# Audio tower kernel: the order of work in layers' attention, quarter products for the causal mask, shifted loads of x, and bf16 maxima in the first stage

### What does this kernel compute?

```python
# first stage: tokenizer, then attention of 16 heads of 16 over T=128 tokens, 64 rows
h = _L0_tok_ref(x, ...)                      # [64, 128, 256]
xh = layernorm(h).reshape(B, T, 16, 16)
xc = xh - mean(xh, axis=1)
corr = softmax(einsum('bthd,bThd->bhtT', xc, xc))
h = h + einsum('bhtT,bThd->bthd', corr, xh)
# then two layers on layernorm(h), each: attention, then a gated feed-forward part
def _layer(x, ...):
    h = shift_token(x)                       # columns 128..255 come from the token before, 0 for the first
    q, k, v = split(h @ wqkv)                # 8 heads of 64
    q, k = rotary_xpos(l2norm(q) * qs, l2norm(k) * ksc)
    sim = where(j > i, -max, 8 * q @ k.T)    # one window of 128: causal
    x = x + (softmax(sim) @ v) @ wo
    ...                                      # feed-forward, not touched
```

### Which lines change?

In the first stage the maxima, their transpose and the selecting matrix are bf16, and the transpose is written as a product with the bf16 identity. In layers' attention:

- the squares (ScalarE) and their sums (VectorE) come at the end of a step instead of ahead of the rotation, and the next projection waits for the squares, not for the rotation;
- GpSimd takes the power for the keys, scales the keys, and then takes the power for the queries;
- the two exponential groups of a row, and the two normalisations, run one behind the other;
- the mask is four products on quarters of the array (the quarter that is never masked is only 0 and gets none), issued before the wait for the queries and keys; the wait for the exponentials moves ahead of the product with v;
- x is loaded in two transfers, the second one token lower, so that the split into high and low parts is one instruction each and not two;
- the lower bound on the sums of squares is a tensor operand.

```diff
@@ first stage
-        sel = n.sb("sel", [P, 4, P])
-        top = n.sb("top", [P, 4, W])
-        topT = n.sb("topT", [P, P])
+        sel = n.sb("sel", [P, 4, P], BF16)
+        top = n.sb("top", [P, 4, W], BF16)
+        topT = n.sb("topT", [P, P], BF16)
...
-                        pe.transpose(ps_turn[:, 0], top[:].rearrange("p k w -> p (k w)"), c["ident"][:]
-                                     ).then_inc(s["mT_ps"], 1)
+                        pe.matmul(ps_turn[:, 0], top[:].rearrange("p k w -> p (k w)"), c["ident_b"][:], start=True,
+                                  stop=True).then_inc(s["mT_ps"], 1)
@@ SyncE, load_row
-            sp.dma_start(x[:, u % 2], xa[t - layer * ROWS]).then_inc(x_ld[u % 2], 16)
+            row = xa[t - layer * ROWS]
+            sp.dma_start(x[:, u % 2, 0:P], row[:, 0:P]).then_inc(x_ld[u % 2], 16)
+            sp.dma_start(x[1:P, u % 2, P:D], row[0:P - 1, P:D]).then_inc(x_ld[u % 2], 16)
@@ GpSimd
-                    pool.tensor_tensor(rn[:, slot], ssm[:], c["neg_half"][:], ALU.pow).then_inc(s["rn_done"], 1)
-                    need(pool, s["rn_done"], b + 1)
+                    pool.tensor_tensor(rn[:, slot, HEADS:], ssm[:, HEADS:], c["neg_half"][:, HEADS:], ALU.pow
+                                       ).then_inc(s["rn_done"], 1)
+                    need(pool, s["rn_done"], 2 * b + 1)
                     need(pool, s["roped"], b + 1)
                     kh = qk[:, slot, 1].rearrange("p (h d) -> p h d", d=HD)
                     pool.tensor_tensor(kh, kh, ...).then_inc(s["qk_done"], 1)
+                    pool.tensor_tensor(rn[:, slot, 0:HEADS], ssm[:, 0:HEADS], c["neg_half"][:, 0:HEADS], ALU.pow
+                                       ).then_inc(s["rn_done"], 1)
@@ ScalarE: on(1) moves from between exps(t, u, 0) and exps(t, u, 1) to behind the copy to oT_hi
-                    need(act, s["qk_ps"], b + 1)
+                    need(act, s["rot_b"], b + 1)
                     need(act, s["normed"], 2 * b - 1)
                     act.activation(sq[:]..., ps_qk[:]..., ACT.Square).then_inc(s["squared"], 1)
-                    act.activation(xT_hi[:, u % 2, 0], ps_x[:, 0:P], ACT.Copy).then_inc(s["xT_hi"], 1)
-                    act.activation(xT_hi[:, u % 2, 1, 1:P], ps_x[:, P:2 * P - 1], ACT.Copy).then_inc(s["xT_hi"], 1)
+                    act.activation(xT_hi[:, u % 2].rearrange("p k n -> p (k n)"), ps_x[:, 0:D], ACT.Copy
+                                   ).then_inc(s["xT_hi"], 1)
@@ VectorE: normalise(t, 0) moves behind the rotation, the sums of squares to the end of the step
-                    need(dve, s["squared"], b + 1)
+                    need(dve, s["qk_ps"], b + 1)
                     need(dve, s["roped"], b)
                     dve.tensor_tensor(rot_a[:], ps_qkh, ...)
...
+                    need(dve, s["squared"], b + 1)
+                    need(dve, s["rn_done"], 2 * b)
+                    dve.tensor_reduce(ss[:], sq[:], AX_X, ALU.add).then_inc(s["normed"], 1)
+                    need(dve, s["normed"], 2 * b + 1)
+                    dve.tensor_tensor(ssm[:], ss[:], tiny[:], ALU.max).then_inc(s["normed"], 1)
@@ TensorE, projection
-                    need(pe, s["rot_a"], b)
-                    need(pe, s["rot_b"], b)
+                    need(pe, s["squared"], b)
@@ TensorE, mask and scores
+                if on(2):
+                    need(pe, s["exp_done"], 2 * (t - 2))
                 if on(4):
                     ...                      # the products of v and ET
                 if on(2):
                     b = t - 2
+                    for r in range(2):
+                        own = slice(r * HD, (r + 1) * HD)
+                        eye, rule = c["ident_b"][own, own], c["causal"][own]
+                        pe.matmul(ps_s[0:HD, r], eye, rule.rearrange("p i n -> p (i n)"),
+                                  start=True, stop=False, skip_group_check=True)
+                        pe.matmul(ps_s[HD:P, r].rearrange("p (i n) -> p i n", n=P)[:, :, HD:P], eye, rule[:, :, 0:HD],
+                                  start=True, stop=False, skip_group_check=True)
                     need(pe, s["qT_done"], b + 1)
                     need(pe, s["kT_done"], b + 1)
-                    need(pe, s["exp_done"], 2 * b)
-                    for r in range(2):
-                        pe.matmul(ps_s[:, r], c["ident_b"][:], c["causal"][:].rearrange("p i n -> p (i n)"),
-                                  start=True, stop=False, skip_group_check=True)
```

More of the change, by code:

```diff
@@ L257, in _ @@
                                    base=0, pattern=[[-1, P]], channel_multiplier=1).then_inc(made, 1)
-                pool.affine_select(out=c["causal"][:], in_=c["causal"][:], compare_op=ALU.is_ge, fill=MASKED, base=0,
-                                   pattern=[[0, 4], [-1, P]], channel_multiplier=1).then_inc(made, 1)
+                for r in range(2):
+                    own = c["causal"][r * HD:(r + 1) * HD]
+                    pool.wait_ge(made, r + 2)
+                    pool.affine_select(out=own, in_=own, compare_op=ALU.is_ge, fill=MASKED, base=0,
+                                       pattern=[[0, 4], [-1, P]], channel_multiplier=1).then_inc(made, 1)
+                pool.wait_ge(made, 4)
                 tables.clear(pool)
@@ L549, in body @@
                         need(pe, s["outT_ready"], b - 1)
-                        pe.transpose(ps_turn[:, 0], top[:].rearrange("p k w -> p (k w)"), c["ident"][:]
-                                     ).then_inc(s["mT_ps"], 1)
+                        if isinstance(t, int) and b == 0:
+                            pe.wait_ge(made, 2)
+                        pe.matmul(ps_turn[:, 0], top[:].rearrange("p k w -> p (k w)"), c["ident_b"][:], start=True,
+                                  stop=True).then_inc(s["mT_ps"], 1)
                     if on(OUT):
@@ L787, in layers @@
         xT_lo = m.sb("xT_lo", [P, 2, KD, P], F32R)
+        tiny = m.sb("tiny", [P, 2 * HEADS])
         ss = m.sb("ss", [P, 2 * HEADS])
@@ L1019, in body @@
                     need(act, s["v_ps"], t - 1)
-                    act.activation(xT_hi[:, u % 2, 0], ps_x[:, 0:P], ACT.Copy).then_inc(s["xT_hi"], 1)
-                    act.activation(xT_hi[:, u % 2, 1, 1:P], ps_x[:, P:2 * P - 1], ACT.Copy).then_inc(s["xT_hi"], 1)
+                    act.activation(xT_hi[:, u % 2].rearrange("p k n -> p (k n)"), ps_x[:, 0:D], ACT.Copy
+                                   ).then_inc(s["xT_hi"], 1)
                 if on(3):
                     exps(t, u, 0)
-                if on(1):
-                    b = t - 1
-                    need(act, s["qk_ps"], b + 1)
[L1028 to L1031, removed]
                     exps(t, u, 1)
@@ L1049, in body @@
                     act.activation(oT_hi[:].rearrange("p k n -> p (k n)"), ps_v[:], ACT.Copy).then_inc(s["oT_hi"], 1)
+                if on(1):
+                    b = t - 1
+                    need(act, s["rot_b"], b + 1)
+                    need(act, s["normed"], 2 * b - 1)
+                    act.activation(sq[:].rearrange("p h d -> p (h d)"), ps_qk[:].rearrange("p a n -> p (a n)"),
+                                   ACT.Square).then_inc(s["squared"], 1)
                 if on(3):
@@ L1137, in body @@
                 if on(0):
-                    need(dve, s["xT_hi"], 2 * t + 2)
-                    dve.tensor_tensor(xT_lo[:, u % 2, 0], ps_x[:, 0:P], xT_hi[:, u % 2, 0].bitcast(F32), ALU.subtract
+                    need(dve, s["xT_hi"], t + 1)
+                    dve.tensor_tensor(xT_lo[:, u % 2].rearrange("p k n -> p (k n)"), ps_x[:, 0:D],
+                                      xT_hi[:, u % 2].rearrange("p k n -> p (k n)").bitcast(F32), ALU.subtract
                                       ).then_inc(s["xT_lo"], 1)
[L1141 to L1144, removed]
                 if on(1):
                     b = t - 1
-                    need(dve, s["squared"], b + 1)
+                    need(dve, s["qk_ps"], b + 1)
                     need(dve, s["roped"], b)
@@ L1157, in body @@
                 if on(3):
+                    normalise(t, 0)
                     normalise(t, 1)
@@ L1166, in body @@
                     dve.tensor_tensor(x_new[:, slot], ps_x[:, D:2 * D], x_res[:, slot], ALU.add).then_inc(s["x_done"], 1)
[L1167 to L1172, removed]
                 if on(2):
@@ L1179, in body @@
                     need(dve, s["top_done"], b + 1)
-                    need(dve, s["rn_done"], b + 1)
+                    need(dve, s["rn_done"], 2 * b + 2)
                     need(dve, s["exp_done"], 2 * b)
@@ L1299, in body @@
                 if on(0):
-                    need(pe, x_ld[u % 2], 16 * (2 * i + u // 2 + 1))
-                    need(pe, s["xT_lo"], 2 * t)
+                    need(pe, x_ld[u % 2], 32 * (2 * i + u // 2 + 1))
+                    need(pe, s["xT_lo"], t)
                     need(pe, s["x_done"], t - 5)
@@ L1311, in body @@
```

(15 more changed lines are left out.)

### What does the profiler show before the change?

The page is one execution under the profiler, slowest core; times in us unless marked ns, Lnnn a source line. Parts: engine busy times, 40 slices in busy tenths (PEclk is TensorE's granted clock), DMA queues, the critical chain, the costliest instruction groups (busy, mean ns, idle before and its releaser), DMA issues.

```text
span 2813.7 us, 68420 instructions
## 1 busy us (share of the span) xinstructions
PE 2682.4 (95%) x23682; PEld 2303.7 (82%) x23808; DVE 2019.9 (72%) x3899; ACT 1713.8 (61%) x4309; POOL 1414.7 (50%) x1337
## 2 busy tenths in 40 slices
PE   6999999968999999997999998999999999899998
PEld 5888888856888888886888886888888888788887
DVE  5666666638888888886755555888888888566664
ACT  3566666536777777775444443777777777444442
POOL 7777777659666666664100004866666666000000
PEclk9999999989999999999999999999999999999999
DMA  1011111021111111111211111111111111222221
GB/s 30 29 34 34 33 33 33 32 80 48 38 36 39 39 39 34 39 39 59 69 56 55 55 57 39 46 39 34 39 39 39 35 38 42 72 78 78 71 78 45
DMA packets 149226, 130.42 MB, mean 46 GB/s; under 512 B 23110, under 2 KB 147304, under 8 KB 149077
## 3 DMA queue, kind: packets, MB, share of 16 engines
q1 hardware_dynamic: 146773, 119.87, 14.1%
q0 software_dynamic: 2304, 8.47, 1.0%
HBM read 77.54 MB, written 50.33 MB: 45 GB/s over the span
## 4 chain that ended last, share of the span: by engine, by line
PE 70%; SPq 2%; DVE 2%; issue 2%; ACT 1%; DMA 0%; POOL 0%; DVEq 0%; ACTq 0%; POOLq 0%
PE const_banks L1292 6%; PE const_banks L1281 6%; PE const_banks L1283 6%; PE const_banks L1294 6%; PE const_banks L1282 6%; PE const_banks L1293 6%; PE const_banks L1375 5%; PE const_banks L1360 4%; PE const_banks L1385 4%; PE const_banks L1348 4%; PE const_banks L1404 3%; PE const_banks L1405 3%; PE const_banks L1406 3%; PE const_banks L1337 2%; PE const_banks L1336 2%; PE const_banks L1335 2%
## 5 line engine op out<-in xcount | busy, mean ns | idle before, releaser
L943 POOL TENSOR_TENSOR attn_qk<-attn_rot_a,attn_rot_b 128x1024 f32<-128x1024 f32 x128 | 364.3, 2846 | 448.3 <-PE const_banks L1348 368.5
L1007 ACT ACTIVATE attn_E<-const_banks,attn_nbias,attn_rn 128x128 f32<-128x128 f32 x1024 | 456.1, 470 | 17.4 <-DVE attn_nbias L1182 17.2
L949 POOL TENSOR_TENSOR attn_rn<-attn_ssm,const_neg_half 128x16 f32<-128x16 f32 x128 | 372.7, 2912 | 16.4 <-DVE attn_ssm L1172 5.5
L930 POOL TENSOR_TENSOR ffn_rstd<-ffn_var,const_neg_half 128x4 f32<-128x4 f32 x32 | 32.3, 1009 | 686.2 <-DVE ffn_var L1107 686.2
L1292 PE MATMUL const_banks<-weights_w_hi,attn_xT_hi 128*128 128x512 f32 x768 | 317.7, 414 | 4.7 <-DVE attn_rot_b L1153 4.1
L1294 PE MATMUL const_banks<-weights_w_hi,attn_xT_lo 128*128 128x512 f32 x768 | 304.0, 396 | 0.0
L1293 PE MATMUL const_banks<-weights_w_lo,attn_xT_hi 128*128 128x512 f32 x768 | 302.4, 394 | 0.0
L1207 DVE SCALAR_TENSOR_TENSOR ffn_gated<-const_banks,weights_b_col,ffn_gate 128x512 f32<-128x512 f32 (+1 forms) x192 | 143.6, 748 | 215.5 <-ACT ffn_gate L1075 208.3
L1281 PE MATMUL const_banks<-ffn_xT_hi,ffn_w_hi 128*128 128x512 f32 x704 | 282.5, 401 | 6.9 <-DVE ffn_xT_lo L1119 5.4
L1283 PE MATMUL const_banks<-ffn_xT_hi,ffn_w_lo 128*128 128x512 f32 x704 | 279.1, 396 | 0.0
L1282 PE MATMUL const_banks<-ffn_xT_lo,ffn_w_hi 128*128 128x512 f32 x704 | 279.0, 396 | 0.0
(11 more groups left out here) (170 smaller groups left out, 7882.8 us busy)
## 6 DMA issues: line engine op xcount, KB each, us to landing
attn_x_<-xa SPq DMA_DIRECT2D x128, 128.0 KB, 2.0
attn_x_res<-xa SPq DMA_DIRECT2D x128, 128.0 KB, 2.1
xb<-attn_x_new SPq DMA_DIRECT2D x128, 128.0 KB, 1.7
ffn_x_<-xb SPq DMA_DIRECT2D x32, 512.0 KB
h<-ident_h SPq DMA_DIRECT2D x64, 128.0 KB, 1.7
xa<-ident_n SPq DMA_DIRECT2D x64, 128.0 KB, 1.7
xa<-ffn_x_new SPq DMA_DIRECT2D x16, 512.0 KB, 3.6
ffn_add<-h SPq DMA_DIRECT2D x16, 512.0 KB, 6.9
```

The costliest lines, as they stand in the source:

```text
L943: pool.tensor_tensor(qk[:, slot].rearrange("p a n -> p (a n)"), rot_a[:].rearrange("p a h d -> p (a h d)"), rot_b[:].rearrange("p a h d -> ...
L949: pool.tensor_tensor(rn[:, slot], ssm[:], c["neg_half"][:], ALU.pow).then_inc(s["rn_done"], 1)
L1007: last = act.activation(E[:, r, i], ps_s[:, r, i * P:(i + 1) * P], ACT.Exp, bias=nbias[:, r, i:i + 1], scale=rn[:, slot, h:h + 1], accum_o ...
```

### What were the times without the change?

| what | us |
|---|---|
| median of 3 runs | 2816.48 |
| profiled execution, its own time | 2815.47 |
| its span | 2813.7 |
| TensorE busy, of the span | 2682.4 (95%) |
| VectorE / ScalarE / GpSimd busy | 2019.9 / 1713.8 / 1414.7 |
| stretch 0 to 700 us: TensorE busy | 636.32 |
| stretch 1750 to 2000 us (attention of layer 2): TensorE busy | 243.59 |
| same stretch: VectorE / ScalarE / GpSimd busy | 211.55 / 192.47 / 176.95 |
| first stage, one row (start of L561 to its next start) | 8.63 |
| attention, one row (start of L1029 to its next start) | 10.39 |
| idle of ScalarE before L1055, one row | 1.61 |
| first stage, maxima L415 (2 per row) | 1.22 each |

### What was predicted before the run?

The prediction took TensorE to bound both changed stages. 2816 us less 38 us (first stage) and 38 us (layers) gave 2740 us; with 8 us kept back it forecast 2748 us, range 2722 to 2782.

### What happened to the run time?

Run time went down by 1.7%.

| | before | after |
|---|---|---|
| median | 2816.49 us (4 runs, 2812.47 to 2817.98) | 2766.42 us (4 runs, 2765.25 to 2768.39) |
| ratio, with its 95% interval | | 0.9825 (0.981 to 0.984) |
| span of the profiled execution | 2813.7 | 2764.5 |

The change makes the kernel 50 us faster. It was forecast to save 68 us (2748 us, range 2722 to 2782). Two landmarks on TensorE divide the span of both traces: the subtractions of the maxima in the first stage, and the transposes of x in the attention of each layer. All numbers are differences of starts, in us.

The account below looks back on a forecast made before the run.

Parts of the forecast that it names:

- the first stage: Subtraction of the maxima: 16 bf16 records for 32 fp32 at 0.034 us each; 0.6 us in each of 64 rows, 38 us.
- the transpose of the maxima: First stage, fused transpose just ahead of the subtraction: it halves too in bf16, saving about 0.05 us.
- The quarter mask: Layers' attention: four quarter products overlap, about 0.21 us instead of 0.43; with the hidden gap 0.30 us per row, 38 us.
- the issue gap of 0.16 us: Layers' attention, ahead of the mask's two full products: waits for the keys move behind the mask, where this gap is hidden.
- The split load of x has a whole row of slack: Layers' attention, loading x in two transfers: a whole row of slack, no cost entered in the sum.
- The new order of squares, keys and exponentials: Layers: squares last, keys first shorten projection to qk; TensorE waited for that only 2.1 us in 400, worth little alone.
- The new wait of the projection for the squares: Layers' attention: should be met, since ScalarE idles 1.61 us where the squares go.
- 8 us kept back: Whole kernel: 8 us held back from the savings for waits that show once TensorE is shorter.

### Why was the prediction right in direction and range, and high by 18 us in what it promised?

**The main cause of the 50 us is the first stage.** With the bf16 maxima, transpose and selecting matrix alone the kernel took 2776.3 us, 41 us below the kernel before (2817.0 us beside it). The prediction had 38 us for it, from 16 records in place of 32 at an unchanged 0.034 us each. The mechanism was right and the term a little small: the next product now starts 0.33 us after the subtraction and not 1.10 us, which is 0.77 us and not 0.55 us, since a bf16 record takes 0.021 us. The 0.05 us that the prediction added for the transpose of the maxima did not come. Over the whole stage 40.7 us in 63 steps, 0.65 us per row, reached the end; where the other 0.12 us went was not looked for. That the sum of 0.60 us lies so near is in part luck: one term was too small and one did not exist.

**The quarter mask was right in its mechanism.** The prediction read from half-array products, sixteen of which take as long as eight full ones, that products on separate quarters overlap, and took 0.21 us for the four in place of 0.43 us, a saving of 0.22 us. The trace has all four starting within 0.01 us, and the stretch from the product with v to the scores is 0.20 us shorter (1.36 us after 1.56 us). Set back to two full products, with all else as changed, the kernel took 2785.9 us, 19.5 us more.

**The step that failed is the issue gap of 0.16 us ahead of the mask.** The prediction counted on hiding a part of it by the new place of the waits: it took 0.30 us per row, 38 us in 128 rows, where its own price of the quarters is 0.22 us. The gap was never there. The waits before the change count it 38 times in 400 us, in a stretch of 38 rows, and the trace has 38 records of the mask in that stretch where the program issues two in each row. One of the two records is lost, and its time shows as idle. The weight loads of the same products were not lost. The kernel before, grouped by line (records, busy us and mean ns, idle us before them):

```profile
L1370 PE MATMUL const_banks<-const_causal,const_ident_b 128*128 128x512 bf16 x130 | 49.2, 381 | 26.5 <-issue 19.7 <-ACT attn_kT L1044 5.7 <-ACT attn_qT L1042 1.0
L1370 PEld LDWEIGHTS const_banks<-const_causal,const_ident_b 128*128 128x128 bf16 x256 | 14.5, 97 | 28.6 <-issue 21.5 <-ACT attn_qT L1042 7.1
```

Put to the test, two full products at the new place, with no wait of the scores ahead of them, left the row at 10.40 us and showed the same gap. With the quarters the row shrank by 0.19 us, from 10.39 to 10.20 us, and not by 0.30 us.

**Not all rows give it.** The sum took 128 rows alike. Added to the kernel that has only the bf16 first stage, the quarter mask brought 18.8 us (2776.3 to 2757.5 us), not the 24 us that 0.19 us in 128 rows make. The fifteen steps from the first row of layer 1 to the sixteenth took 147.5 us with it and 147.3 us without it, which is 3 us of the loss: there other engines set the row. The waits of TensorE from 565 to 1280 us in the kernel after (L1315 are the transposes of x; L1357 those of queries and keys, which wait for GpSimd's scaling of the keys):

```profile
PE const_banks L1315 <- DMA attn_x_<-xa: 17.0, 2, 14.3
PE const_banks L1357 <- POOL attn_qk L963: 10.4, 5, 4.7
```

The same view of the kernel before, 606 to 1320 us (its lines are L1305 and L1348):

```profile
PE const_banks L1305 <- DMA attn_x_<-xa: 11.3, 1, 11.3
...
PE const_banks L1348 <- POOL attn_qk L953: 3.9, 4, 2.2
```

GpSimd splits the weights of the next part in the first six of these steps (607 to 671 us in the kernel after). In the new order its scaling of the keys comes late: in a filled row it ended at 1864.19 us and TensorE's transposes of the keys began at 1864.48 us, where the old order left 2.3 us (1912.56 to 1914.86). In full rows that still suffices; in the first rows it is waited for. With x in one transfer in both, the new order makes the attention of each layer about 1.4 us longer than the old (638.9 against 637.5 us, 636.5 against 635.2 us), which is within what two traces differ by.

**"The split load of x has a whole row of slack" failed.** In the filled loop it holds, and the row is 10.20 us with either load. It doesn't hold for the first rows of a layer, where TensorE waits for x at once. The shifted half has 127 rows, moves on one DMA engine at 20 to 24 GB/s, and the first transpose of x came 5.5 us after the issue in place of 2.0 us. With x in one transfer again, and all else as changed, the kernel took 2757.5 us and not 2766.4: the load costs 8.9 us. With the 127 rows as 112 and 15 the first transpose came 2.7 us after the issue and the kernel took 2762.9 us, so 3.5 us of the 8.9 come back with the count of rows (more by the ratios to the kernel before, 0.9825, 0.9801 and 0.979, whose first two intervals overlap). The page DMA: Bandwidth & Descriptors of the Trainium skill (Why a DMA increments its semaphore by 16 and not by 1) says that the number of engines is the largest up to 16 that divides the slowest dimension of both sides, and names 127 partitions with one engine. The 0.07 of sixteen engines that was busy in this stretch agrees. By that rule 112 rows get sixteen and 15 rows fifteen, and the landing in about 2 us agrees.

TensorE's clock was low for longer too. In the kernel after, TensorE was granted 0.50 of full speed, the level of 1.2 GHz, from 565 to 595 us: in the last rows of the first stage, then while it had nothing to do for 14 us, and in the first rows of layer 1. The granted clock was 0.71 in the five us that followed. Stretches of 5 us (the last three columns are the clock, the DMA share and GB/s; the first figure behind the length is TensorE's busy time):

```profile
565.00:570.00 5.00, 4.16 (x68) 3.11 (x72) 1.18 (x5) 2.54 (x3) 4.08 (x5) 0.50 0.09 30
...
585.00:590.00 5.00, 0.66 (x2) 0.29 (x2) 0.17 (x1) 0.38 (x1) 4.39 (x8) 0.50 0.32 82
590.00:595.00 5.00, 3.06 (x9) 2.48 (x10) 0.68 (x2) 0.38 (x1) 0.00 (x0) 0.50 0.44 131
595.00:600.00 5.00, 4.47 (x15) 3.35 (x13) 2.21 (x3) 0.60 (x1) 0.00 (x0) 0.71 0.07 20
```

From 580 to 600 us the clock was 0.55 in the kernel after and 0.67 in the one with x in one transfer. The late x can't be the whole reason: from 571 to 577 us, before x was loaded and in a part of the program that is the same in both, it was 0.50 and 1.00. How much of the remaining 5.4 us is clock and how much is the extra issues and the smaller packets was not taken apart and stays open.

**The new order of squares, keys and exponentials is worth nothing that can be measured here,** much as the prediction said ("worth little alone"). Two kernels with the bf16 first stage, the quarter mask and x in one transfer, one in the old order and one in the new and with the lower bound on the sums of squares as a tensor operand, took 2757.52 and 2757.49 us. The old order was free to use the shorter row, and TensorE was the limit in both: between 1750 and 2150 us it was busy 399.95 and 400.00 us. VectorE went from 348 to 316 us of these 400, time that it spent idle. The new wait of the projection for the squares was met, as forecast: TensorE waited for them 2.4 us in all.

In sum: 41 us from the first stage, 19 us from the mask, 0 from the order, -9 us from the load of x, which is 51 us against the measured 50. The prediction's terms were 38 and 38 us, less 8 us kept back. Against them the mask gave 19 us less (by these estimates 10 for the gap that did not exist, 4 for the quarters' size, 5 for rows that TensorE did not set), the load took 9 us that stood nowhere in the sum, and the first stage gave 3 us more. The 8 us were kept back for waits that show once TensorE is shorter. In full rows next to none showed (0.7 us in 400); that they covered a part of losses of another kind was luck.

### What carries over to other kernels?

Before a short idle time ahead of a pair of equal instructions is counted as a wait, count the records, also against the weight loads: if half are missing, the idle time is the lost one, and moving waits can't win it. Count a saving per row only for rows in which the shortened engine sets the pace, and look at the first rows of each stage by themselves. When a transfer is shifted by one row, look at the number of rows that is left, and at who waits for it first after a barrier. When an instruction gets faster together with a change of its form and of its place, compare rows in which the other engines do the same beside it before the form gets the credit.

### What did the runs show of the hardware that was not expected?

VectorE's bound on the sums of squares, 128x16 elements, took 0.76 us on average as an operation with a scalar, and after the change 0.19 us with a tensor operand (both between 1750 and 2150 us). The form is not what made it faster. The timeline of the kernel before shows what the time is:

```profile
1905.53 2.89 POOL L943 TENSOR_TENSOR attn_qk<-attn_rot_a,attn_rot_b 128x1024 f32<-128x1024 f32 x1 [3.36 <-PE const_banks L1348]
...
1907.70 0.76 DVE L1172 TENSOR_SCALAR attn_ssm<-attn_ss 128x16 f32<-128x16 f32 x1
```

It ends at 1908.46 us, 0.04 us after GpSimd's addition at 1908.42 us. In the first rows of layer 1 it took 1.42 us and ended at 637.53 us, 0.03 us after the addition's end at 637.50 us; one row later it began at 642.82 us, when GpSimd's instruction had 0.15 us to go, and took 0.19 us. So it waits for GpSimd's running instruction.

The tensor form waits too. In the kernel after, the new order puts it where GpSimd has nothing to do: in 121 of 128 rows GpSimd was idle when it started, and it took 0.17 to 0.18 us. In the rows in which the addition ran beside it, it again ended with the addition:

```profile
600.36 2.37 POOL L952 TENSOR_TENSOR attn_qk<-attn_rot_a,attn_rot_b 128x1024 f32<-128x1024 f32 x1 [10.56 <-DVE attn_rot_b L1161]
...
602.55 0.21 DVE L1201 TENSOR_TENSOR attn_ssm<-attn_ss,attn_tiny 128x16 f32<-128x16 f32 x1
...
647.00 3.45 DVE L1201 TENSOR_TENSOR attn_ssm<-attn_ss,attn_tiny 128x16 f32<-128x16 f32 x1
...
648.03 2.38 POOL L952 TENSOR_TENSOR attn_qk<-attn_rot_a,attn_rot_b 128x1024 f32<-128x1024 f32 x1
```

The first ends at 602.76 us, 0.03 us after the addition at 602.73 us. The second began while GpSimd issued transfers, took 3.45 us and ended at 650.45 us, 0.04 us after the addition at 650.41 us. The GPSIMD Engine Reference of the Trainium skill (Specifications) lists the SBUF interfaces as shared with VectorE, in contention with its instructions in a two-port mode or with two SBUF inputs. The tensor form has two inputs in SBUF, and its waits agree with that. For the scalar form the trace shows the wait and not the mode.

GpSimd's addition of 128x1024 took 2.85 us on average before and 2.39 us after, between 1750 and 2150 us; what shortened it was not taken apart. Neither could show in the time, as VectorE and GpSimd are not the limit.
